# A wait for landed rows in front of each group's gathers in two edge stages

### What does this kernel compute?

```python
# layer 0
h = (x @ W).reshape(N, H, C)
e = jax.nn.leaky_relu(a_src[src] + a_dst[dst], NEG_SLOPE)
e_exp = jnp.exp(e - e_max[dst])
alpha = e_exp / (e_sum[dst] + 1e-16)
out = jax.ops.segment_sum(h[src] * alpha[:, :, None], dst, num_segments=N)
...
# layer 1
h = jax.nn.silu(edge_scalars @ fc_w1 * (1.0 / math.sqrt(NES))) * SILU_NORM
w = h @ fc_w2 * (1.0 / math.sqrt(FCN))
xg0 = y0[edge_src]
xg1 = y1[edge_src]
mid0 = w_a * xg0 * ea0
...
agg = jax.ops.segment_sum(mids, edge_dst, num_segments=n)
```

### Which lines change?

In front of every group but the first, GpSimd waits until all gathers of the group before it have landed. The wait stands ahead of the wait for the staged indices.

```diff
@@ edges0, block.gpsimd
                     def step(g, s, lo, hi, k):
+                        if lo >= 1:
+                            hold(pool, s_gat[(s - 1) % SLOTS], (g // SLOTS + (s > 0)) * 16 * GT)
                         if lo < SLOTS:
                             at = srcI[:, g * GT:(g + 1) * GT]
                         else:
@@ edges1, block.gpsimd
                     def step(g, r, lo, hi, c):
+                        if lo >= 1:
+                            hold(pool, s_gat[(r - 1) % PER], (c + (r % PER > 0)) * 16 * T1)
                         if lo < PER:
                             at = srcI[:, g * T1:(g + 1) * T1]
                         else:
```

### What did one profiled run look like?

The page is one execution under the profiler, slowest core; times in us unless marked ns, Lnnn a source line. Parts: engine busy times, 40 slices in busy tenths (PEclk is TensorE's granted clock), DMA queues, the critical chain, the costliest instruction groups (busy, mean ns, idle before and its releaser), DMA issues. The chain is left out here.

```text
span 4463.4 us, 78133 instructions
## 1 busy us (share of the span) xinstructions
PE 3399.0 (76%) x22728; PEld 2484.3 (56%) x22728; DVE 2258.7 (51%) x6165; ACT 1457.8 (33%) x4662; POOL 1823.4 (41%) x1962
## 2 busy tenths in 40 slices
PE   6576777776777678799867777877877778778679
PEld 4465666666656566688634444444444444446668
DVE  5445555545554467566534444444444444456732
ACT  5122222222222136323223433333334333323612
POOL 3555555555555421111244444444444444442134
PEclk9778777777787799899878888777788787878889
DMA  6323222223232346323222222222222222233611
GB/s 191 109 78 81 78 79 80 80 79 82 77 84 79 81 124 192 105 83 90 82 76 68 67 64 67 63 64 67 65 65 64 68 65 64 67 81 96 177 39 49
DMA packets 330288, 375.91 MB, mean 84 GB/s; under 512 B 179374, under 2 KB 236790, under 8 KB 329946
## 3 DMA queue, kind: packets, MB, share of 16 engines
q0 software_dynamic: 89712, 230.26, 18.5%
q1 hardware_dynamic: 238666, 140.84, 12.2%
q10 hardware_dynamic: 1696, 2.62, 0.2%
HBM read 310.75 MB, written 62.84 MB: 84 GB/s over the span
## 5 line engine op out<-in xcount | busy, mean ns | idle before, releaser
L1971 POOL DMA_INDIRECT e_rows<-tab,e_ix x804 | 760.0, 945 | 1027.0 <-ACT e_ix L2016 822.8
L581 POOL DMA_INDIRECT e_rows<-tab,e_ix x805 | 760.7, 945 | 691.8 <-ACT e_ix L689 462.4
L982 PE MATMUL e_pU<-e_ohp,e_rows 128*128 128x128 f32 x3340 | 578.0, 330 | 166.9 <-issue 158.0
L2221 PE MATMUL e_pU<-e_msg,e_oh 128*32 128x128 f32 (+1 forms) x6672 | 520.1, 334 | 221.9 <-issue 216.6
L982 PEld LDWEIGHTS e_pU<-e_ohp,e_rows 128*128 128x128 f32 x3340 | 532.5, 242 | 208.1 <-issue 202.4
L2151 DVE TENSOR_TENSOR e_msg<-e_pW,e_rows 128x256 f32<-128x256 f32 x417 | 176.5, 423 | 899.9 <-remote 619.8
L2221 PEld LDWEIGHTS e_pU<-e_msg,e_oh 128*32 128x32 f32 x6672 | 283.8, 119 | 442.4 <-issue 386.4
L695 ACT CAST e_ohT<-e_pT 64x640 bf16<-64x640 f32 x167 | 114.4, 685 | 948.2 <-remote 617.2
L2207 PE MATMUL e_pW<-e_w,e_hT 64*128 64x256 f32 x1668 | 379.1, 495 | 58.9 <-DVE e_msg L2153 26.3
L2153 DVE TENSOR_TENSOR e_msg<-e_pW,e_rows 128x384 f32<-128x384 f32 x834 | 422.1, 548 | 0.0
L963 PE MATMUL e_pT<-ident,e_oh 128*64 128x128 f32 x835 | 151.8, 319 | 233.2 <-DVE e_oh L488 124.7
(11 more groups left out here) (453 smaller groups left out, 6005.7 us busy)
## 6 DMA issues: line engine op xcount, KB each, us to landing
e_rows<-tab,e_ix POOLq DMA_INDIRECT x1609
xnT<-f_xnT SPq DMA_DIRECT2D x25, 250.0 KB, 3.2
e_xk<-xnT SPq DMA_DIRECT2D x25, 250.0 KB
xnT<-b_xT SPq DMA_DIRECT2D x25, 250.0 KB, 2.9
m_xnT<-xnT SPq DMA_DIRECT2D x25, 250.0 KB
xnT<-m_xT SPq DMA_DIRECT2D x25, 250.0 KB, 2.7
ffn_norm<-xnT SPq DMA_DIRECT2D x25, 250.0 KB
tab<-f_hrow SPq DMA_DIRECT2D x25, 227.5 KB
```

The costliest lines, as they stand in the source:

```text
L581: nc.gpsimd.indirect_dma_start(out=rows[:, s, j, :], out_offset=None, in_=env["tab0"], in_offset=bass.IndirectOffsetOnAxis(ap=at[:, j:j + ...
L982: nc.tensor.matmul(pU[:, s % 2, 2 * W * k:2 * W * (k + 1)], rows[:, s, j, 128 * k:128 * k + 128], ohp[:, s % 3, j, 2 * k:2 * k + 2, :], st ...
L1971: nc.gpsimd.indirect_dma_start(out=rows[:, r % PER, j, :], out_offset=None, in_=env["tab1"], in_offset=bass.IndirectOffsetOnAxis(ap=at[:, ...
L2221: last = nc.tensor.matmul(u8[:, 0:8:2, :] if c == 0 else u8[:, 1:2 + 2 * c:2 * c, :], oh[:, r % 2, ST * i + j, c, :], m[:, 0:4, :] if c == ...
```

### How fast was the old version?

| | |
|---|---|
| median of 3 runs | 4468.96 us |
| profiled execution, its own time | 4465.27 us |
| its span in the profile | 4463.4 us |
| PE (TensorE matmul) busy | 3399.0 us, 76% |
| DVE (VectorE) busy | 2258.7 us, 51% |
| ACT (ScalarE) busy | 1457.8 us, 33% |
| POOL (GpSimd) busy | 1823.4 us, 41% |
| queue of the gathers, share of 16 DMA engines | 18.5% |
| granted TensorE clock, mean | 0.82 of full speed |

### Faster or slower?

The edit saved 2.0% of the run time.

The changed kernel took 4383.9 us (median of 8 runs, 4372.17 to 4403.11) against 4475.88 us (8 runs) of the kernel before: a ratio of 0.9797, 95% interval 0.9774 to 0.9819. That is 2.0% faster; the forecast was 4469 us, in a range of 4459 to 4484.

What follows compares the result with a forecast made beforehand. Neither edge stage was taken as bound by gathers: GpSimd waits for the scalar engine's staged indices, which wait for an old group's sums. The change summed to zero, perhaps a microsecond per stage start: 4469 us, range 4459 to 4484.

Steps and rivals of the forecast that it cites:

- The change removes nothing: Both edge stages: the wait takes no work away and only adds the time from a group's last gather issue to its landing.
- the sum is zero: Whole kernel: nothing of the added wait reaches the path of TensorE and VectorE; perhaps a microsecond for each stage start.
- The delay itself: GpSimd, both edge stages: landing after the last issue adds about 1.3 us a group, 2.3 us as upper estimate.
- The claim that the delay would not reach the path: First stage: a group holds GpSimd 7.6 to 8.5 us, under the 8.97 us period; second: 8.8 to 9.8 under 13.3.
- At a stage's start the prefetch slows: Start of a stage: prefetch goes from 6.25 to at most 8.5 us a group, still under the 8.97 us period.
- The rival of the prediction: First stage: some 55 groups, delayed 1.3 us each, reach the path: 72 us, time 4541 us; chance of slower 0.12.

Runs made afterwards that it cites:

- run 43: Not a label of a follow-up run: the kernel before issued the gathers of two groups in one run, 43 times; its measured time was 4475.88 us.

### Why was the prediction wrong?

**The main cause.** The kernel became 2.0% faster because GpSimd's pause between groups keeps TensorE from being stopped; this is shown for the first stage, which gave 55.9 of the 94.4 us, and in part for the second. In both edge stages TensorE, in the midst of matmuls that wait for nothing, stops or crawls while GpSimd issues gather after gather without a pause. A "stop" here is a gap of over 0.48 us between two starts of TensorE in one line of matmuls. In the first stage such stops came to 290 us before and 25 us after; the stage went from 1491.5 to 1435.6 us. The gain is smaller than the stops that went, because GpSimd's own loop then became the limit. The kernel before issued the gathers of two groups in one run 43 times, and of 274 us of stops 192.6 us lay between the sixth gather of such a run and the landing of its tenth. Two kernels bracket it on chips that also ran the kernel before: with the wait set one gather later, so that the runs are broken but the rows still come 14.8 us ahead, the first stage took 1435.3 us, where the same chip needs 1486.4 us without; with a wait for the group two before, which hardly ever holds GpSimd, the time was 1.0024 of the old.

The granted clock is no rival in the first stage, though it rose from 0.78 to 0.81 with the change. With the wait one gather later TensorE was as busy as in the unchanged stage on that chip (1049.6 and 1047.6 us), and the 51 us gained came from its idle time, 43 us of them from stops (294 to 251 us). In the changed kernel itself GpSimd sets the pace, and TensorE is idle as long as before (439.7 and 438.9 us): it waits for VectorE instead of stopping.

**"The change removes nothing", "the sum is zero".** This is the step that failed. The prediction weighed the new wait only as a delay of rows, and took the issuing of gathers as free for the other engines. The page of before already showed that it was not: 158.0 us of TensorE's idle time in front of L982, the sums of the first stage, were put down to "issue", which is to say to nothing in the profile, in a line that has no wait between its 20 matmuls. The same group of the page, before and after (busy us, mean ns | idle before, releaser):

```profile
L982 PE MATMUL e_pU<-e_ohp,e_rows 128*128 128x128 f32 x3340 | 578.0, 330 | 166.9 <-issue 158.0
```

```profile
L984 PE MATMUL e_pU<-e_ohp,e_rows 128*128 128x128 f32 x3340 | 564.5, 343 | 12.7 <-issue 6.7
```

That idle time lay on the path.

**The delay itself was sized too small, and a misreading hid it.** The landing was put at 1.3 to 2.3 us; GpSimd's wait measured 453.0 / 166 = 2.7 us, more than the upper estimate. The 2.3 us came from a row read wrong: in the row of busy tenths the DMA engines go quiet at the end of the 26th slice, at 1019.5 us and not at 1020.2, which is 1.5 us behind the issue. The claim that the delay would not reach the path still held against the old period, by little: 8.65 us a group is under 8.97. But it became the path of the new kernel. VectorE now waits 490.5 us for landed rows, and the gain stops where GpSimd's own loop of 8.66 us begins.

**"At a stage's start the prefetch slows", at no gain.** In the second stage the whole gain came at the start. Before, 30 gathers went out in one run, and TensorE handled one matmul about every 2.1 us. Its timeline in the kernel before:

```profile
2250.19 0.58 PE L2221 MATMUL e_pU<-e_msg,e_oh 128*32 128x256 f32 x1 [1.51 <-issue]
2252.29 0.58 PE L2221 MATMUL e_pU<-e_msg,e_oh 128*32 128x256 f32 x1 [1.52 <-issue]
```

The windows view of 20 us shortly behind the stage's start (columns: length, busy time of PE, weight loads, DVE, ACT and POOL with instructions, granted clock, DMA share, GB/s), before and after:

```profile
2240.00:2260.00 20.00, 6.53 (x39) 2.54 (x39) 1.35 (x3) 2.48 (x18) 15.13 (x17) 0.66 0.39 108
```

```profile
2192.00:2212.00 20.00, 16.38 (x110) 8.66 (x113) 12.10 (x30) 5.26 (x26) 11.35 (x12) 0.83 0.30 83
```

These are 39 matmuls against 110. The first 20 groups took 280.1 us before and 230.1 us after; the other 118 groups gave 11.5 us back. Of the 50 us, 22 us are idle time of TensorE (72.4 to 50.5 us) and 28 us busy time (207.7 to 179.6 us) at a granted clock of 0.78 before and 0.89 after. Breaking the run is not enough there: with waits in the first four groups alone those 20 groups took 274.6 us, and with a pause of only about 1.3 us between the runs 276.6 us. The gain lasts only while the new wait, and not ScalarE, sets when a run starts. GpSimd's loop then took 9.8 to 10.2 us a group and the groups were read every 11.5 us, so the gathers crept ahead: by 6.7 us at group 5, 18.1 us at group 15 and 31 us or more from group 20 on. From there each run was released by ScalarE at the same place of the group, and the period was 13.5 us, as before or a little more (13.4 us). That this place matters is shown by a kernel that only moved the run behind TensorE's sums, and with it shortened the lead from some 35 to 20 us: 1481.5 us for the second stage in place of some 1840 us, 8.1% off the whole time, and 231.6 us for the first 20 groups although the run of 30 stayed. How the place costs is not shown. Of the 2.8 us a group that this kernel gained, gaps within the sums are only 0.2 us, waits of TensorE for ScalarE's copy of the sums 1.0 us, and busy time 1.5 us, at a granted clock of 0.91 in place of 0.79. So the tested change took 38.5 us of some 360 that lay there.

**The rival of the prediction** (some 55 groups that follow at once on the one before start late and reach the path, 72 us slower) did not occur: the first stage became shorter.

**What stays open** is how GpSimd's gathers stop TensorE, and what raised the granted clock in the second stage, where it gave more than half of the gain. It is not the bytes moved: with a quarter of them the stops stayed at 324 us and the time at 1.0012. It is hardly the fetching of instructions, as far as the trace records it: in the kernel before only 2 packets of the instruction queues fell between 400 and 1500 us. The Trainium skill, page "SBUF — State Buffer", section "SBUF: two separate sides", says that a DMA can't be slowed by a compute operation nor the reverse, and that TensorE never waits on anyone for its ports. The kernel that gathered a quarter of each row agrees in so far as bytes don't matter; but TensorE did stop, for 153.1 us in one line, and the page names nothing that would do it.

### What carries over to other kernels?

Idle time of TensorE put down to "issue" inside a line without waits is a cost that something else causes; look at what GpSimd does then, and in which gather of its run. Where gathers run beside short matmuls, try them in short runs with a pause between, and try each run behind the sums of the group rather than wherever a buffer comes free; here the place was worth 8.1% and the pause 2.0%. Read TensorE's idle and busy time apart before naming a cause: in the second stage more than half of either gain was busy time at a higher granted clock. Being further ahead with a prefetch is not better by itself: ask where in the period its issuing falls.

### What was not expected of the hardware?

- TensorE fell to one matmul per 2.1 us during a run of 30 gathers, while ScalarE kept its rhythm of one short instruction every 0.1 us at the same time.
- A drain on GpSimd behind a fill of 0.20 us, after gathers, held the next gather back by 2.84 us, about as long as the wait for the landed rows (2.70 us).
- The same program took 4413.39 us on one chip and 4468.56 and 4476.76 us on two others, 1.4% apart, while the spread on one chip was 0.4 to 0.6%. The wait in the first stage was worth 26 us on the fast chip and 45 to 56 us in the other two pairs of traces. With the wait GpSimd sets the pace, and the stage took 1434.7 to 1441.0 us in all three traces of it.
